# A gated cross-attention and mixture-of-experts kernel: prologue reordered, row statistics spread over the attention steps, one more context buffer

**Profiler page.** The page is one execution under the profiler, slowest core; times in us unless marked ns, Lnnn a source line. Parts: engine busy times, 40 slices in busy tenths (PEclk is TensorE's granted clock), DMA queues, the critical chain, the costliest instruction groups (busy, mean ns, idle before and its releaser), DMA issues.

```text
span 568.4 us, 21827 instructions
## 1 busy us (share of the span) xinstructions
PE 526.3 (93%) x8243; PEld 438.8 (77%) x8243; DVE 430.9 (76%) x1245; ACT 309.2 (54%) x685; POOL 378.3 (67%) x842
## 2 busy tenths in 40 slices
PE   3868999999999999999999999999797999999991
PEld 1346877888887887888888888878655999999991
DVE  3279765788888998888777777767876888888871
ACT  1324545555555555576655655545305777777770
POOL 7643374566767767778778677777750676776764
PEclk9768999999999999999999999999879999999997
DMA  7900522202202112022021120100122332222110
GB/s 176 246 11 1 142 64 79 59 15 60 73 12 72 32 49 73 11 73 65 21 72 44 36 74 27 51 18 12 35 83 59 88 101 80 74 80 77 45 44 9
DMA packets 53589, 34.75 MB, mean 61 GB/s; under 512 B 6034, under 2 KB 50910, under 8 KB 53488
## 3 DMA queue, kind: packets, MB, share of 16 engines
q1 hardware_dynamic: 47104, 24.38, 16.2%
q0 software_dynamic: 4352, 8.53, 4.6%
q10 hardware_dynamic: 2032, 0.46, 0.4%
HBM read 24.22 MB, written 9.65 MB: 60 GB/s over the span
## 4 chain that ended last, share of the span: by engine, by line
PE 54%; issue 16%; POOL 12%; DVE 11%; DMA 2%; ACT 2%; SPq 1%; POOLq 1%; ACTq 0%; DVEq 0%
PE PS L1108 12%; POOL out L474 8%; PE PS L1061 8%; PE PS L1078 8%; PE PS L1091 8%; PE PS L1048 5%; PE PS L1135 4%; DVE nm L554 3%; DVE st L501 2%; DVE rinv L562 2%; POOL rows L434 2%; PE PS L1069 1%; PE PS L1042 1%; POOL carrier L464 1%; DMA ctxp<-in_ctx 1%
## 5 line engine op out<-in xcount | busy, mean ns | idle before, releaser
L894 ACT ACTIVATE shared<-PS 104x768 f32<-104x768 f32 x128 | 103.6, 810 | 62.7 <-PE PS L1091 62.5
L554 DVE TENSOR_REDUCE nm<-PS 128x8 f32<-128x616 f32 x128 | 102.1, 798 | 38.0 <-PE PS L1061 31.8
L1078 PE MATMUL PS<-xT,kbd 32*104 32x128 f32 x1536 | 117.8, 285 | 0.0
L1061 PE MATMUL PS<-kbd,xT 32*128 32x308 f32 x512 | 103.9, 483 | 0.0
L474 POOL DMA_INDIRECT out<-res,tin x72 | 78.0, 1083 | 29.5 <-issue 29.5
L1078 PEld LDWEIGHTS PS<-xT,kbd 32*104 32x104 f32 x1536 | 90.8, 167 | 0.2
L562 DVE RECIPROCAL rinv<-PS 128x128 f32<-128x128 f32 x64 | 61.2, 957 | 25.9 <-PE PS L1108 24.9
L434 POOL DMA_INDIRECT rows<-X,pos_i x64 | 66.0, 1031 | 18.5 <-issue 8.0
L1091 PEld LDWEIGHTS PS<-moving,pairsel 128*104 128x104 bf16 x768 | 56.5, 128 | 15.4 <-issue 12.7
L1091 PE MATMUL PS<-moving,pairsel 128*104 128x128 bf16 x768 | 67.2, 224 | 0.0
L405 POOL CAST nm<-nm 128x16 bf16<-128x16 f32 x64 | 13.3, 208 | 77.4 <-DVE nm L554 77.4
(11 more groups left out here) (200 smaller groups left out, 1070.3 us busy)
## 6 DMA issues: line engine op xcount, KB each, us to landing
ctxq<-in_ctx SPq DMA_DIRECT2D x32, 154.0 KB
tin<-rows SPq DMA_DIRECT2D x72, 66.0 KB, 1.9
X<-in_x SPq DMA_DIRECT2D x8, 512.0 KB, 7.0
ctxp<-in_ctx SPq DMA_DIRECT2D x16, 154.0 KB
ctxq<-in_ctx SPq DMA_DIRECT2D x16, 104.0 KB
ctxq<-in_ctx SPq DMA_DIRECT2D x16, 102.0 KB
out<-res,tin POOLq DMA_INDIRECT x72, 2.5
w2n<-in_ew SPq DMA_DIRECT2D x1, 1024.0 KB, 5.9
```

The source lines that it names most:

```text
L554: nc.vector.tensor_reduce(nm[:, b % 2, 2 * u * GH:2 * (u + 1) * GH].rearrange("p (g i) -> p g i", g=2), PS[:, 0:2, 0:GK].rearrange("p g (i ...
L894: nc.scalar.activation(PT[:, b % 2, 2 * u:2 * u + 2, :], PS[0:CR, 2 + 2 * u:4 + 2 * u, 0:CH * P], ACT.Exp, scale=float(1.0 / np.sqrt(HD))) ...
L1061: ins = nc.tensor.matmul(PS[:, v, 0:GK].rearrange("p (i k) -> p i k", k=SK), xT[r, q % 2, j * P:(j + 1) * P], kbd[r, q % 2, j, :, 0:SK], s ...
L1078: nc.tensor.matmul(PS[0:CR, 2 + g, c * P:(c + 1) * P], kbd[r, q % 2, j].rearrange("p i k -> p (i k)")[:, c * CR:(c + 1) * CR], xT[r, q % 2 ...
```

**Old kernel.**

- time, median of 3 runs: 571.67 us (571.56 to 572.09)
- profiled execution: its own time, span of its instructions: 570.28 us, 568.4 us
- busy share PE, DVE, POOL, ACT: 93%, 76%, 67%, 54%
- chain that ended last: PE 54%, issue 16%, POOL 12%, DVE 11%, DMA 2%, ACT 2%
- mean granted clock of PE: 0.967 of full

**Computes.**

```python
def attention(key, query, value, mask, Wq, Wk, Wv, Wo, bo):      # 16 heads of 8 features
    k, q, v = (each head of key, query, value) @ Wk.T, Wq.T, Wv.T
    product = where(mask == 0, -1e20, q @ k.T) / sqrt(8)
    return softmax(product) @ v, heads joined, @ Wo.T + bo
def ffn(x, ...):
    h = layernorm(x) * gamma + beta
    shared = silu(h @ ternary(sw1).T) @ ternary(sw2).T
    e, p = the best of 8 experts by softmax(h @ router_w.T), and its probability
    return shared + p * silu(h @ ternary(ew1[e]).T) @ ternary(ew2[e]).T
x = x + tanh(g_xattn) * attention(ctx, layernorm(x), ctx, mask, ...)
x = x + tanh(g_ffn) * ffn(layernorm(x), ...)
```

**Patch.**

- SP: the context quad `ctxp` gets two buffers and two semaphores, so that it is loaded a quad further ahead. The x loads become 4, 4 and then 8 batches each (`XSTART`). SP takes over most weight loads from ACT (Wo, the gates, bo, router, gamma, beta), and the zeroed context buffers are waited for one at a time.
- POOL: `onesb`, `ident`, `identb` come first, each with a semaphore of its own. The memsets of `ctxq` and `vm` go to DVE; of `kbd` only the pad column is zeroed. `build_lists` is cut in six parts behind the splits of steps 4 to 9. In steps 1 to 14 POOL makes a first guess of `rstd` of one quad by its power operation (`guess_root`), in place of ACT's square root and DVE's reciprocal.
- DVE: `pairsel` comes from two small additions and one addition of 16 x 77 elements a row. The prologue takes statistics and scales of 4 and 4 batches in place of 8. The other 56 batches follow at four a step in steps 0 to 13, their `scales` in steps 3 (8 batches), 7 (16) and 15 (32).
- ACT: no square root in step 3; the tanh comes behind `xn` of the second quad.
- PE: nine fillers at the start rather than six, and 2, 2, 8 and 3 further on rather than 6, 4 and 2. The transposes of Wo and the router go to the end of step 0, the product `WVO` to step 1 (`weigh(0)` waits for it), both into bank 7.

The core of the diff:

```diff
+XSTART = (0, 4, 8, 16, 24, 32, 40, 48, 56)
-        ctxp = sb("ctxp", [SK, QB, D])
+        ctxp = sb("ctxp", [SK, 2, QB, D])
...
+        STATS = {0: ((8, 12), None), 1: ((12, 16), None), 2: ((16, 20), None), 3: ((20, 24), (2, 4)),
+                 4: ((24, 28), None), 5: ((28, 32), None), 6: ((32, 36), None), 7: ((36, 40), (4, 8)),
+                 8: ((40, 44), None), 9: ((44, 48), None), 10: ((48, 52), None), 11: ((52, 56), None),
+                 12: ((56, 60), None), 13: ((60, 64), None), 15: (None, (8, 16))}
+        STATS_FOR = {0: 1, 1: 2, 2: 3, 4: 4, 8: 5}
...
             def load_ctxp(q):
-                ge(sp, ctxT_psum, q)
-                sp.dma_start(ctxp[:], ...).then_inc(ctxp_in, 16)
+                ge(sp, ctxT_psum, q - 1)
+                sp.dma_start(ctxp[:, q % 2], ...).then_inc(ctxp_in[q % 2], 16)
+            load_ctxp(0)
             load_x(0)
-            load_ctxp(0)
+            load_ctxp(1)
             load_x(1)
-            sp.wait_ge(ctx_zeroed, 1)
+            sp.dma_start(wo_sb[:], A["Wo"][:, :]).then_inc(w_in, 16)
...
+            load_x(2)
+            sp.wait_ge(zeroed, 1)
             load_ctx(0, 0)
+            sp.dma_start(bo[:], A["bo"].unsqueeze(0).broadcast_to([P, D])).then_inc(w_in, 16)
...
+            load_x(3)
+            load_ctxp(2)
+            sp.wait_ge(zeroed, 2)
+            load_ctx(1, 1)
             for q in range(2, NQ):
-                load_ctxp(q)
+                if q + 2 < NQ:
+                    load_ctxp(q + 2)
                 load_ctx(q, q % 2)
...
+            def guess_root(q):
+                pool.wait_ge(guess_in, q - 1)
+                of = slice(q * QB, (q + 1) * QB)
+                step(nc.gpsimd.tensor_tensor(ve[:, of], mv[:, of, 1], eps[:], ALU.add))
+                nc.gpsimd.tensor_tensor(rstd[:, of], ve[:, of], mhalf[:], ALU.pow).then_inc(guessed, 1)
...
+                if 1 <= b <= 14:
+                    guess_root(b + 1)
+                if 4 <= b < 10:
+                    build_lists(b - 4)
...
+            nc.vector.memset(ctxq[:, 0], 0.0).then_inc(zeroed, 1)
+            nc.vector.memset(pads[:, :, SK:SP], 0.0)
+            dve.wait_ge(ident_ready, 1)
+            step(nc.vector.tensor_tensor(headpart[:], identb[:, 0:H], identb[:, H:2 * H], ALU.add))
+            step(nc.vector.tensor_tensor(headpart[:], headpart[:], identb[:, 2 * H:3 * H], ALU.add))
+            nc.vector.tensor_tensor(pads[:, :, 0:SK], headpart[:].unsqueeze(2).broadcast_to([P, H, SK]),
+                                    identb[:, MR:P].unsqueeze(1).broadcast_to([P, H, SK]), ALU.add).then_inc(pairs_ready, 1)
...
+            scales(slice(0, QB), 1)
+            gather_stats(QB, 2 * QB)
+            add_eps(slice(QB, 2 * QB), 2)
+            nc.vector.memset(ctxq[:, 1], 0.0).then_inc(zeroed, 1)
+            scales(slice(QB, 2 * QB), 2)
+            nc.vector.memset(vm[:], 0.0).then_inc(zeroed, 1)
...
-                if t < 4:
-                    gather_stats(FIRST * (2 * t + 1), min(FIRST * (2 * t + 3), B))
-                if t == 3:
-                    add_eps(slice(FIRST, B), 2)
-                if t == 4:
-                    scales(slice(FIRST, B), 2)
+                batches, quads = STATS.get(t, (None, None))
+                if batches:
+                    gather_stats(*batches, guess_in)
+                if quads:
+                    scales(slice(quads[0] * QB, quads[1] * QB), {2: 3, 4: 4, 8: 5}[quads[0]])
...
+                if t == 0:
+                    take_constants()
+                if t == 1:
+                    keep_wvo()
...
-                if t == 3:
-                    roots_of(slice(FIRST, B), 2)
```

More of the change, by code:

```diff
@@ L319, in band @@
                                              pattern=[[-s, c] for s, c in pattern], channel_multiplier=-cm))
+            step(nc.gpsimd.memset(onesb[:], 1.0))
+            pool.sem_inc(ones_ready, 1)
             step(nc.gpsimd.memset(ident[:], 0.0))
@@ L331, in _ @@
             pool.sem_inc(masks_early, 1)
-            step(nc.gpsimd.memset(ctxq[:], 0.0))
-            pool.sem_inc(ctx_zeroed, 1)
-            step(nc.gpsimd.memset(kbd[:], 0.0))
+            step(nc.gpsimd.memset(kbd[:].rearrange("p s j i k -> p (s j i) k")[:, :, SK:SP], 0.0))
             step(nc.gpsimd.tensor_tensor(rowsel[:], headsel[:, 0:GH, 0], headsel[:, GH:2 * GH, 0], ALU.add))
@@ L337, in _ @@
                 step(nc.gpsimd.tensor_tensor(rowsel[:], rowsel[:], headsel[:, g * GH:(g + 1) * GH, 0], ALU.add))
-            step(nc.gpsimd.memset(vm[:], 0.0))
-            step(nc.gpsimd.memset(own[:], 1.0))
-            for c in range(CH):
-                band(own[:, c], [[-SP, GH], [0, HD]], CR * c, SK - 1 - CR * c, 1)
-            for t, value in ((mhalf, -0.5), (threehalf, 1.5), (minus, -1.0), (var_scale, 1.0 + EPS), (var_add, EPS * EPS), (zeroq, 0.0)):
-                step(nc.gpsimd.memset(t[:], value))
             def expand_keys(b):
@@ L352, in expand_keys @@
                                         rowsel[:].unsqueeze(2).broadcast_to([P, GH, SK]), ALU.mult).then_inc(kbd_ready, 1)
+            step(nc.gpsimd.memset(own[:], 1.0))
+            for c in range(CH):
+                band(own[:, c], [[-SP, GH], [0, HD]], CR * c, SK - 1 - CR * c, 1)
+            for t, value in ((mhalf, -0.5), (eps, EPS), (threehalf, 1.5), (minus, -1.0), (var_scale, 1.0 + EPS), (var_add, EPS * EPS), (zeroq, 0.0)):
+                step(nc.gpsimd.memset(t[:], value))
             for b in range(QB):
@@ L355, in _ @@
                 expand_keys(b)
-            step(nc.gpsimd.memset(pairsel[:], 0.0))
-            pairs = pairsel[:].rearrange("p g i k -> p (g i) k")[:, :, 0:SK]
-            step(nc.gpsimd.affine_select(out=pairs, in_=pairs, compare_op=ALU.not_equal, fill=1.0,
-                                         base=-MR, pattern=[[0, H], [-1, SK]], channel_multiplier=1))
-            for part_ in range(PARTS):
-                step(nc.gpsimd.affine_select(out=pairs, in_=pairs, compare_op=ALU.not_equal, fill=1.0,
-                                             base=-part_ * H, pattern=[[-1, H], [0, SK]], channel_multiplier=1))
@@ L363, in _ @@
[L363 to L379 removed]
+            pool.wait_ge(zeroed, 3)
@@ L504, in gather_stats @@
                     ins = nc.vector.bn_aggr(mv[:, b, :], st[:, b, :])
-                step(ins)
+                if signal is None:
+                    step(ins)
+                else:
+                    ins.then_inc(signal, 1)
             def add_eps(of, nth):
@@ L511, in scales @@
             def scales(of, nth):
-                dve.wait_ge(sd_ready, nth)
-                step(nc.vector.reciprocal(rstd[:, of], sd[:, of]))
+                if nth <= 2:
+                    dve.wait_ge(sd_ready, nth)
+                    step(nc.vector.reciprocal(rstd[:, of], sd[:, of]))
+                else:
+                    dve.wait_ge(guessed, of.stop // QB - 2)
                 step(nc.vector.tensor_tensor(sd[:, of], rstd[:, of], rstd[:, of], ALU.mult))
@@ L527, in _ @@
             step(ins, qk_ready)
-            step(nc.vector.tensor_scalar(maskneg[:], mask_i[:].unsqueeze(1).broadcast_to([P, GH, SK]), 0.0, MASKED,
-                                         ALU.is_equal, ALU.mult))
+            gather_stats(0, QB)
+            add_eps(slice(0, QB), 1)
+            dve.wait_ge(mask_in, 16)
+            nc.vector.tensor_scalar(maskneg[:], mask_i[:].unsqueeze(1).broadcast_to([P, GH, SK]), 0.0, MASKED,
+                                    ALU.is_equal, ALU.mult)
             step(nc.vector.tensor_scalar(maskpad[:, MR:P], mask_i[:], 0.0, MASKED, ALU.is_equal, ALU.mult), maskpad_ready)
+            dve.wait_ge(MT_psum, 1)
@@ L532, in _ @@
+            nc.vector.tensor_copy(MT[:], PS[:, 1, 0:P]).then_inc(MT_copied, 1)
             step(nc.vector.tensor_reduce(seen[:], maskneg[:, 0], AX.X, ALU.max))
             step(nc.vector.tensor_scalar(seen[:], seen[:], 0.0, None, ALU.is_equal))
-            gather_stats(0, FIRST)
-            add_eps(slice(0, FIRST), 1)
-            dve.wait_ge(MT_psum, 1)
-            step(nc.vector.tensor_copy(MT[:], PS[:, 1, 0:P]), MT_copied)
-            scales(slice(0, FIRST), 1)
-            dve.wait_ge(w_in, 16 * N_W)
@@ L551, in take_max, with keep_wvo @@
+            def keep_wvo():
+                dve.wait_ge(wvo_psum, 1)
+                step(nc.vector.tensor_scalar(WVO[:], PS[:, 7, 0:D], tgx[:], None, ALU.mult), wvo_copied)
             def take_max(b, u):
@@ L841, in make_xn @@
             def make_xn(q, pair):
-                if q == 2:
-                    act.wait_ge(stats_ready, 2)
+                if q in STATS_FOR and pair == 0:
+                    act.wait_ge(stats_ready, STATS_FOR[q])
                 if pair == 0:
```

171 lines of the change are left out of this document (94 added, 77 removed).

**Forecast.** PE bounds the middle; the first 57 us, a chain of DVE, ACT and DMA, can be won. 7.8 + 9.8 + 1.15 - 2.0 - 1.5 = 15.2 us off 570.28 gives 555.1, median 556.5; 552 to 563.5 holds over 8 in 10.

**Outcome.** The edit saved 2.6% of the run time.

The changed kernel takes 556.18 us (median of 4 runs, 553.58 to 558.42) against 571.62 (568.55 to 572.09) for the kernel before on the same chip: ratio 0.9738, with an interval of 0.9706 to 0.9769, faster by 15.4 us. The forecast was 556.5. The profiled execution took 558.42 us (span 556.6), the slowest of the four, so traces compared alone show a smaller gain than the medians do: 11.8 us of span.

What follows compares the result with a forecast made beforehand.

Steps and rivals of the forecast that it cites:

- Start: Prologue up to step 0's first row maximum: it comes at 19.3 instead of 27.14, 7.8 us gained.
- the eight fillers: Prologue on PE: at 0.46 us each they run until 15.6 and delay the transposes of `xn`, costing 1.5 us.
- The cover of DVE's new head: Start of the prologue: the wait for Wk covers DVE's half `ctxq` memset and `pairsel`; cost nothing, or 1 us with early loads.
- Steps 0 to 4: First five steps: fewer statistics and moved work make them 25.1 us against 34.9, 9.8 us gained.
- Steps 5 to 17: Later steps: DVE's statistics and `scales` cost 2.0 us, POOL's additions 1.5; the context wait saves 1.15.
- The mechanism for POOL in step 8: Step 8: batch 11's keys come about 3 us late, holding ACT's copy, exponential and PE; 1.5 us reach PE.
- Context wait: PE's idle time for `ctxp` at 91.70 goes with the second buffer: 1.15 us gained.
- The clock rival: Steps 0 to 2: PE stays at the low clock level, costing 6 to 7 us, time 563; chance 0.14.
- The start gains half: Prologue: weights queued behind x and context, mask possibly later, costing 4 us, time 560.5; chance 0.13.
- the guesses take the path of every step: POOL between `split_max` and the keys: guesses and list parts delay PE, 7 us slower, 578.5; chance 0.05.
- All hidden: Later steps: nothing of the 3.5 us of DVE's and POOL's additions shows, time 553; chance 0.10.

Runs made afterwards that it cites:

- eighth experiment: Changed kernel with POOL's guesses and list parts kept off the steps with `root`, later scales, plus eight fillers in step 0: 553.46 us, ratio 0.9679.
- first experiment: The changed kernel run again with no edit: 555.83 us, ratio 0.9729 to the kernel before.
- last experiment: Changed kernel with `pairsel` built on POOL by a memset and four selects instead of DVE's additions: 558.81 us, ratio 0.9805.
- fourth experiment: Changed kernel with five fillers behind the keys and three behind the constant transposes in step 0: 554.06 us, ratio 0.9713.
- second experiment: Changed kernel with statistics of batches 8 to 63 back in steps 0 to 3, ACT's square root back, no guesses: 559.07 us, ratio 0.9807.
- fifth experiment: Changed kernel with a single `ctxp` buffer again, its loads a quad later: 560.01 us, ratio 0.9806.
- third experiment: Changed kernel with guesses and list parts moved off the steps with `root`, and step 15's scales moved to step 25: 553.43 us, ratio 0.9704.
- relieved kernels: Four variants of the changed kernel with POOL's guesses and list parts moved off steps with `root`, three also with step 0 fillers: 553.43, 553.46, 554.25, 553.88 us.

**Why the prediction was right, and where its terms were off.**

The time was forecast at 556.5 and came at 556.18. By the trace the start of step 5 was forecast at 44.4 and came at 44.38. Both are helped by errors that cancel, and the first by one thing more: the ledger of the profiled execution ends at 13.5 us gained, its span at 11.8, where 15.2 was forecast. The medians differ by 15.4 because that execution was the slowest of its four. That the time agrees to 0.3 us is luck; that the gain is made before step 5 and in part paid back behind it is not.

- *Start, forecast 7.8, measured 10.8.* The order of events held, and `nmr` was ready at 10.5, not 12.0. Three steps of the working failed. Wk landed at 5.3, not 7.2, because its own transfer took 3.8 us in the new order, not the 5.7 of the earlier trace rows; and the mask was there at 7.5. And the eight fillers didn't hold up the transposes: I priced them at 0.46 each from the earlier trace rows, the low clock, and they ran at 0.24. The transposes waited for `xn`, as 1.43 us of PE's idle time say, and started at 12.34, not 15.6. The forecast's order did come in the eighth experiment, where the clock was low at that point: there the fillers took 3.62 us, 0.45 each, the transposes followed them at 14.21 without a wait, and the first maximum came 0.7 later than in the first experiment. Last, I had let DVE's second statistics, the other `ctxq` half and `vm` end well before the first maximum. With PE done at 15.2 they were what it waited for, until 16.36: about 1.2 us of the start are left there, and the pause of 1.26 us that took the clock down lies behind it. Other orders of DVE weren't tried. The cover of DVE's new head was real: 2.81 us for its two large operations, and 1.09 of idle time behind it, which the last experiment confirms from the other side (3.55 us of idle time without `pairsel`).
- *Steps 0 to 4, forecast 9.8, measured 6.9.* The term was mis-sized by the rival that I gave 0.14: the clock fell in the pauses of the maxima, to 0.50 from 19 to 25 us. I had argued that fillers up to 19 us left no pause, but the first maximum came at 16.4, and the pause lay there. All of the miss is in steps 0 and 1: 5.0 and 6.1 us where 4.2 and 4.0 were forecast. The price was overstated (6 to 7 us for three steps): with the pauses filled, in the fourth experiment, steps 0 to 4 take 25.6 us, 1.2 and 2.4 less than in the two executions without, and near the 25.1 of the forecast. The second experiment confirms the rest, statistics out of these steps, at 6.5 to 7.7.
- *Steps 5 to 17, forecast 2.0 plus 1.5 lost and 1.15 gained, measured 4.2 net.* The mechanism for POOL in step 8 was right to the instruction: the keys late by the guess and `root`, ACT's copy behind them, the exponential behind the copy, PE behind that. Its size was 3.4 in place of 1.5. The fourth and the fifth experiment have the same waits without the low clock and put the delay alone at 1.9, near the forecast; the other 1.5 is the clock's fall, a second price that I had only asked for in the first steps. The rest of the ledger: step 13 is 0.45 longer than before, which is gone where steps 11 and 12 have no guess (second and third experiment), so POOL's part without the clock is 2.3. Step 7 loses 0.5 and steps 15 and 16 1.1, the steps of `scales`; step 7 stays long in the third experiment, which keeps its `scales` there, and steps 15 and 16 are near the old pace with the `scales` moved. That makes 1.6 for DVE, against 2.0. Step 12, where I had put 0.4, loses nothing.
- *Context wait, forecast 1.15.* It went, as forecast: step 10 is 1.25 shorter. Its worth in the new schedule is more: the fifth experiment without the buffer shows 4.6 us of waits in two steps that are 7.6 us longer. The wait read before was no measure of what the load would be late by once all else was earlier.
- *Rivals.* The clock rival happened in part. "The start gains half" and "the guesses take the path of every step" did not: the guesses cost in steps 8, 9 and 13 alone, behind the parts of `root`. "All hidden" was wrong by 4.2 us in this kernel and is nearly what the relieved kernels reach: 553.4 to 554.3 us.

The parts aren't additive. Undoing one at a time costs, by the ratios to 0.9729: constants 6.2 us, `pairsel` 4.3, context 4.4, statistics 4.4, fillers 2.5, together 21.8 against 15.5. Each of the ratios is uncertain by 1.5 to 3.8 us either way. What the parts share isn't measured. The clock is a candidate: the constants and the context buffer undone bring pauses and low stretches back, but in the second and the fifth experiment a low stretch of the changed kernel is also gone.

**What to carry to other kernels.**

On an engine whose clock depends on being busy, price every wait of PE twice: its length, and the low-clock stretch that may follow (the same waits in steps 8 and 9 cost 1.9 us in two executions and 3.4 in five); then look for fillers that cost nothing where the wait can't go. When work is moved onto an engine that has idle time on average, take the steps in which something else already stands there, and follow the in-order queues behind it (here POOL's keys, ACT's copy, ACT's exponential, PE). When a change makes the start earlier, list again which loads were just in time before: here the single `ctxp` buffer went from one wait of 1.15 us to two of 2.13 and 2.44. And list what stands on each engine between the new first work and the moment the others are ready for it, as `vm` on DVE here.
